# Eight filler products between a small MLP and the first slice of x are left out

## The chip, the cores and the metric

The kernel runs on the eight cores of one Trainium2 chip, four on each of two dies. Every core works on its own eighth of the batch, with the same program; no core waits for another. The time of a run is the device time of the slowest core, in microseconds (us). The engines are PE (matrix products; PEld is its weight load), DVE, ACT and POOL (elementwise work), and SP, which here issues every transfer (DMA). A product reads two tiles in SBUF and adds into a bank of PSUM.

## The reference

Two layers, each a mixing over the 64 channels followed by a map along the 1024 positions, both added to x (64 batches of 64 x 1024, float32):

```
h   = gelu(gelu(cond @ W0 + b0) @ W1 + b1)            # small MLP, 128 wide
att = softmax(h @ W2 + b2)                            # 8 weights per batch
y   = einsum(att, weight) applied to x over channels, plus att @ bias_k
G   = softmax of the 16 best of 64 scores (y @ Wr.T)
x1  = x + 2 * ((y @ A.T) * G) @ B                     # rank 64*16 = 1024
c   = grouped 9-tap convolution of x1 + cond @ c_weight.T + fside
out = x1 + c @ (qw * sw).T + bias
```

A core holds 8 batches as four tiles of 128 rows (2 batches x 64 channels) by 1024 positions.

## The kernel before

Nothing in it is scheduled by a planner: the order on every engine is the order in which its block of code is written, and semaphores tie the engines together. Operands of the long products are split into a leading part and a rest, so one float32 product is done as three passes.

The work runs in this order. **Start.** SP issues the loads: the MLP's weights, then eight slices of x with the first half of A (`xa`, 128 positions each), the second half of A (`a1`), A in another layout (`an`), later B (`b`), x itself and the quantized weight (`q`). PE runs five filler products (`keep_clock(5)`, L832: 128x512 in bf16, from a tile that DVE sets to one, into a bank that is cleared by its next real user), then the MLP's two products of 8 columns (L966, L968), between which ACT applies the first gelu (L388). Then come the eight filler products of the change. After them `step(c)` multiplies slice c of x by slice c of A (L837, twelve products of 512 columns for a slice, four for each of the three passes, each pass behind a semaphore of its own). ACT prepares the leading parts (`xa_lead`, L394 and L395), DVE the rests (`xa_rest`, L542 and L545).

**Between the steps.** Behind `step(1)` stand the MLP's last products (L975, L979), for whose result DVE waits (softmax, L681) before it makes the rests of slice 3 and all that follows. ACT's second half of A (`a_lead`, L404) waits for `step(c)` to be done with the tile that it overwrites. SP's loads of `an` and `a1` wait for the raw slots, which are free when DVE has made the rests.

**Behind step 7.** ACT copies the four results out (`p_lead`, L414) and sums the rows of `an` (`row_sum`, L409); each sum frees a slot, into which SP loads a part of B. ACT casts B (`b_lead`, L430), and the exponential of the gates (L500) stands behind two of these casts. DVE makes the gates and a rest (`p_lo`, L577), for which PE waits before `mixed(0)` (L880, L882); then follow `rest_of(2)` and `rest_of(3)` (L837, twelve or twenty-four products), `mixed(1)` and `project(0)` (L892, L893, L897), which needs all eight parts of B. Parts 4 to 7 of B are loaded into the slots of parts 0 to 3 when DVE has made their rests (`b_lo`, L615). From there to the end PE runs three more projections, four convolutions (L932, L937) and four products with the quantized weight (L959).

Of the kernel before, what the change touches and what calls it, by code (L numbers as in the profile page):

```python
# [21 lines left out]
def adaln_ffn_core(nc, x, xa, mlp, rowvec, mixk, wr, a1, an, b, q, conv_taps, sw, bias, out):  # L22
    f32, f32r, bf16, i32 = mybir.dt.float32, mybir.dt.float32r, mybir.dt.bfloat16, mybir.dt.int32
    ALU, ACT, AX = mybir.AluOpType, mybir.ActivationFunctionType, mybir.AxisListType

    P = 128
    T, _, L = x.shape
    NG, CG = 4, 16
    C = NG * CG
# [31 lines left out]
    with ExitStack() as ctx:  # L61
# [766 lines left out]
        def _(pe):  # L828
            def keep_clock(n):

                for _ in range(n):
                    pe.matmul(ps[:, P1[0], :], filler[:, 0:P], filler[:, :], start=True, stop=True)  # L832
# [7 lines left out]
            def step(c):  # L840

                for part in range(3):
                    if part == 0:
                        pe.wait_ge(a0_hi_sb, c + 1)
                    elif part == 1:
                        pe.wait_ge(x_lo_sb, c + 1)
                    else:
                        pe.wait_ge(a0_lo_sb, c + 1)
                    for t in range(T):
                        last = hidden_part(P0[t], c, t, part, c == 0, c == LC - 1)  # L850
                        if c == LC - 1 and part == 2:
                            last.then_inc(p_ps, 1)
                if c < LC - 1:
                    last.then_inc(step_ps, 1)
# [111 lines left out]
            pe.matmul(ps[:, SMALL, MLP:MLP + NB], mlp_sb[:, W0:W0 + HID], mlp_sb[:, EMB:EMB + NB], start=True, stop=True).then_inc(hid_ps, 1)  # L966
            pe.wait_ge(hid_sb, 1)
            pe.matmul(ps[:, SMALL, MLP + NB:MLP + 2 * NB], mlp_sb[:, W1:W1 + HID], h_mlp[:, 0, :], start=True, stop=True).then_inc(hid_ps, 1)  # L968
            keep_clock(8)
            step(0)  # L970
            step(1)
            pe.wait_ge(consts, 2)
# [158 lines left out]
```

## Time and profile before

| | us |
|---|---|
| five runs | 187.97, 188.58, 188.63, 187.60, 175.54 (median 187.97) |
| the profiled execution | 177.81 |
| its span on the slowest core, core 7 | 176.0 |
| spans of the eight cores | 168.8 to 176.0 |

```profile
span 176.0 us, 2092 instructions; the slowest of 8 cores (168.8 to 176.0 us)
PE 161.4 (92%) x781; PEld 119.9 (68%) x781; DVE 120.4 (68%) x218; ACT 66.3 (38%) x111; POOL 20.3 (12%) x20
PE   5999999999968999099797999999999999999992
PEclk9999999999996599957999999999999999999999
DMA  5899999799940007999714956306123309030121
```

The first line is the span from the first to the last instruction. The second is the busy time of each engine, its share of the span and its instructions. The others cut the span into 40 slices of 4.4 us: the busy share of PE in tenths, the granted clock of PE in tenths of full speed, and the share of the transfer engines.

### The profile page before, as it was taken

Reading aid. Unit: us, or ns where it says so; the run is one execution under the profiler, and the core shown is the slowest. Engines: PE = TensorE matmul, PEld = TensorE weight load, DVE = VectorE, ACT = ScalarE, POOL = GpSimd, SP = SyncE. Lnnn points to the kernel's source line nnn. Section 1 sums busy time; section 2 is a strip of 40 time slices with the busy share of each in tenths; the row PEclk is TensorE's granted clock in tenths of the full one; section 3 lists DMA queues with packets and bytes.
Section 4 is the critical chain, followed back from the end, with each engine's and each line's share of the span. In section 5 each row is a group of like instructions: output and inputs, shape, how many; then the busy total and the mean of one; then the engine's idle time right before and its main releaser. Section 6 shows DMA issues by size and latency. Waiting matters only on the chain.

```text
span 176.0 us, 2092 instructions; the slowest of 8 cores (168.8 to 176.0 us)
## 1 busy us (share of the span) xinstructions
PE 161.4 (92%) x781; PEld 119.9 (68%) x781; DVE 120.4 (68%) x218; ACT 66.3 (38%) x111; POOL 20.3 (12%) x20
## 2 busy tenths in 40 slices
PE   5999999999968999099797999999999999999992
PEld 2488787888846787076645556558557888898881
DVE  1453999958649719152799939997875988878411
ACT  3745667999391022322269470310310040502000
POOL 1000200000000004000040524533201400000000
PEclk9999999999996599957999999999999999999999
DMA  5899999799940007999714956306123309030121
GB/s 96 275 320 328 318 347 345 261 354 237 318 142 4 0 0 216 278 294 333 251 61 15 379 202 154 90 20 176 42 65 71 106 4 234 0 125 0 66 112 61
DMA packets 16332, 29.48 MB, mean 167 GB/s; under 512 B 1218, under 2 KB 9538, under 8 KB 16322
## 3 DMA queue, kind: packets, MB, share of 16 engines
q1 hardware_dynamic: 16322, 29.35, 55.1%
q8 instruction: 6, 0.10, 0.2%
q14 instruction: 4, 0.03, 0.1%
HBM read 25.15 MB, written 4.20 MB: 167 GB/s over the span
## 4 chain that ended last, share of the span: by engine, by line
PE 76%; DMA 11%; ACT 5%; DVE 5%; issue 1%; DVEq 0%; ACTq 0%
PE ps L837 17%; PE ps L959 17%; DMA raw<-b 11%; PE ps L897 8%; PE ps L892 8%; PE ps L893 8%; PE ps L932 5%; PE ps L832 3%; PE ps L880 3%; PE ps L937 2%; PE ps L869 2%; ACT p_hi L414 1%; PE ps L882 1%; ACT b_hi L430 1%; ACT raw L409 1%
## 5 line engine op out<-in xcount | busy, mean ns | idle before, releaser
L892 PE MATMUL ps<-b_hi,hg_hi 128*128 128x512 f32 x64 | 34.8, 543 | 2.6 <-ACT b_hi L430 1.4
L893 PE MATMUL ps<-b_hi,hg_lo 128*128 128x512 f32 x64 | 25.9, 404 | 0.0
L959 PE MATMUL ps<-q_hi,z_lo 128*128 128x512 f32 x64 | 25.2, 394 | 0.0
L959 PE MATMUL ps<-q_hi,z_hi 128*128 128x512 f32 x64 | 25.0, 391 | 0.0
L837 PE MATMUL ps<-a_hi,x_hi 128*128 128x512 f32 x64 | 23.3, 427 | 0.0
L897 PE MATMUL ps<-b_lo,hg_bf 128*128 128x512 bf16 x64 | 22.4, 388 | 0.0
L837 PE MATMUL ps<-a_hi,x_lo 128*128 128x512 f32 x64 | 21.8, 401 | 0.0
L455 ACT ACTIVATE z_hi<-z 128x512 fp32r<-128x512 f32 x8 | 4.6, 625 | 39.7 <-DVE z L653 39.7
L880 PE MATMUL ps<-agg_hl,p_hi 128*128 128x256 f32 x32 | 11.5, 458 | 6.9 <-DVE p_lo L577 6.9
L363 POOL CAST hg_bf<-hg_hi 128x512 bf16<-128x512 f32 x8 | 8.5, 1093 | 72.9 <-ACT hg_hi L438 72.9
L897 PEld LDWEIGHTS ps<-b_lo,hg_bf 128*128 128x128 bf16 x64 | 6.1, 96 | 14.9 <-issue 13.3
L892 PEld LDWEIGHTS ps<-b_hi,hg_hi 128*128 128x128 f32 x64 | 13.2, 206 | 3.9 <-ACT b_hi L430 1.8
L837 PEld LDWEIGHTS ps<-a_hi,x_hi 128*128 128x128 f32 x64 | 12.9, 206 | 3.1 <-ACT a_hi L395 0.5
L615 DVE TENSOR_TENSOR b_lo<-raw,b_hi 128x1024 bf16<-128x1024 f32 x8 | 10.1, 1270 | 6.3 <-ACT b_hi L430 6.3
L837 PEld LDWEIGHTS ps<-a_hi,x_lo 128*128 128x128 f32 x64 | 12.6, 196 | 2.7
L893 PEld LDWEIGHTS ps<-b_hi,hg_lo 128*128 128x128 f32 x64 | 12.6, 198 | 1.9
L959 PEld LDWEIGHTS ps<-q_hi,z_lo 128*128 128x128 f32 x64 | 12.0, 188 | 2.7
L430 ACT ACTIVATE b_hi<-raw 128x1024 fp32r<-128x1024 f32 x8 | 8.5, 1058 | 14.2 <-DMA raw<-b 14.1
L880 PEld LDWEIGHTS ps<-agg_hl,p_hi 128*128 128x128 f32 x32 | 8.5, 264 | 7.8 <-issue 7.7
L959 PEld LDWEIGHTS ps<-q_hi,z_hi 128*128 128x128 f32 x64 | 12.0, 188 | 2.5
L367 POOL TENSOR_TENSOR xb<-xb,bias_bc 128x1024 f32<-128x1024 f32 x4 | 9.6, 2403 | 24.8 <-DVE xb L629 24.8
L932 PE MATMUL ps<-taps,runs_hi 128*128 128x256 f32 x64 | 12.5, 306 | 0.0
(127 smaller groups left out, 277.7 us busy)
## 6 DMA issues: line engine op xcount, KB each, us to landing
raw<-b SPq DMA_DIRECT2D x8, 512.0 KB, 7.2
raw<-q SPq DMA_DIRECT2D x8, 512.0 KB, 5.4
slot<-xa SPq DMA_DIRECT2D x7, 512.0 KB, 10.2
slot<-an SPq DMA_DIRECT2D x4, 512.0 KB, 17.3
raw<-an SPq DMA_DIRECT2D x4, 512.0 KB, 12.1
xb<-x SPq DMA_DIRECT2D x4, 512.0 KB, 10.1
x_phases<-x_ph SPq DMA_DIRECT2D x4, 512.0 KB, 3.9
runs<-x_phases SPq DMA_DIRECT2D x8, 256.0 KB, 4.3
```

What stands on the lines that cost most here:

```text
L363: pool.tensor_copy(hg_bf[:, cs, ts], hg_hi[:, cs, ts].bitcast(f32)).then_inc(hg_bf_sb, 1)
L367: pool.tensor_tensor(xb[:, t, :], xb[:, t, :], bias_bc[:, :], ALU.add).then_inc(x1_bias, 1)
L430: act.activation(b_hi[:, n, :], raw_of("b", n)[:, :], ACT.Copy).then_inc(b_hi_sb, 1)
L615: dve.tensor_tensor(b_lo[:, n, :], raw_of("b", n)[:, :], b_hi[:, n, :].bitcast(f32), ALU.subtract).then_inc(b_lo_sb, 1)
L832: pe.matmul(ps[:, P1[0], :], filler[:, 0:P], filler[:, :], start=True, stop=True)
L837: return pe.matmul(ps[:, bank, :], w[:, c, t * P:(t + 1) * P], v, start=(first and part == 0), stop=(final and part == 2))
L880: pe.matmul(ps[:, bank, at:at + 2 * P], p_hi[:, t, ks], agg_hl[:, t, :, :].rearrange("p u n -> p (u n)"), start=True, stop=False)
L892: pe.matmul(ps[:, X1[h], :], hg_hi[:, c, ts], b_hi[:, c, hs], start=(c == 0), stop=False)
L893: pe.matmul(ps[:, X1[h], :], hg_lo[:, c, ts], b_hi[:, c, hs], start=False, stop=False)
L897: return pe.matmul(ps[:, X1[h], :], hg_bf[:, c, ts], b_lo[:, c, hs], start=False, stop=(c == JC - 1))
L932: return pe.matmul(ps[:, Z[bt] + g // 2, at:at + 2 * P], runs_hi[:, bt * NG + g, s:s + M], taps[:, s, g, :, :].rearrange("p u n -> p (u n) ...
L959: last = pe.matmul(ps[:, Y[h], :], w[:, c, :], q_hi[:, c, hs], start=(c == 0 and part == 0), stop=(c == LC - 1 and part == 1))
```

## The change

One call in PE's block is left out: the eight filler products behind the MLP's second product. The five fillers ahead of the MLP stay, and so does the tile that they read. No semaphore is set or awaited by the fillers.

```diff
             pe.matmul(ps[:, SMALL, MLP + NB:MLP + 2 * NB], mlp_sb[:, W1:W1 + HID], h_mlp[:, 0, :], start=True, stop=True).then_inc(hid_ps, 1)
-            keep_clock(8)
             step(0)
             step(1)
             pe.wait_ge(consts, 2)
```

## Rows read from the trace of the kernel before

**Rows 1.** All cores: span and mean granted clock of each.
```profile
core 2: 168.8 us, clock 0.990
core 3: 171.2 us, clock 0.980
...
core 7: 176.0 us, clock 0.961
```

**Rows 2.** Chain that ended last, core 7: start, duration (us), engine and line.
```profile
5.02 3.43 PE ps L832 x8
8.44 6.14 PE ps L837 x24
...
30.26 2.72 PE ps L837 x12
...
37.55 0.63 ACT a_hi L404
...
42.23 7.20 DMA raw<-b
...
57.17 7.37 PE ps L837 x24
...
70.48 13.03 DMA raw<-b
83.53 1.07 ACT b_hi L430
```

**Rows 3.** Instructions in time, core 7, PE then ACT: start, duration, [idle before].
```profile
4.42 0.60 PE L968 MATMUL ps<-h_mlp,mlp_sb 128*128 128x8 f32 x2 [0.42 <-ACT h_mlp L388]
4.87 3.57 PE L832 MATMUL ps<-filler 128*128 128x512 bf16 x8
8.07 1.94 PE L837 MATMUL ps<-a_hi,x_hi 128*128 128x512 f32 x4
...
7.40 0.61 ACT L395 ACTIVATE a_hi<-slot 128x512 fp32r<-128x512 f32 x1
```

**Rows 4.** Instructions in time, first products, core 1 and then core 3.
```profile
10.05 1.31 PE L837 MATMUL ps<-a_hi,x_lo 128*128 128x512 f32 x4
11.20 1.07 PE L837 MATMUL ps<-a_lo_front,x_hi 128*128 128x512 f32 x4
...
8.08 1.20 PE L837 MATMUL ps<-a_hi,x_hi 128*128 128x512 f32 x4
```

**Rows 5.** Waits, core 7, DVE and SP: waiter, waited for, us, times, longest.
```profile
DVE l_max L681 <- PE ps L979: 3.9, 1, 3.9
...
SPq L291 <- DVE a_lo_front L551: 4.9, 2, 2.6
```

**Rows 6.** PE's first product behind the pause near 51: cores 7, 3, 2.
```profile
53.67 0.36 PE L880 MATMUL ps<-agg_hl,p_hi 128*128 128x256 f32 x1 [2.51 <-DVE p_lo L577]
...
53.16 0.35 PE L880 MATMUL ps<-agg_hl,p_hi 128*128 128x256 f32 x1 [2.74 <-DVE p_lo L577]
...
52.59 0.36 PE L880 MATMUL ps<-agg_hl,p_hi 128*128 128x256 f32 x1 [1.29 <-DVE p_lo L577]
```

**Rows 7.** Busy time of stretches behind it, cores 7 and 3, PEclk the granted clock.
```profile
core 7: us, PE busy (x) PEld busy (x) DVE busy (x) ACT busy (x) POOL busy (x), PEclk, DMA share, GB/s
54.00:58.00 4.00, 4.00 (x19) 3.19 (x18) 4.00 (x10) 0.00 (x0) 0.00 (x0) 0.51 0.02 4
58.00:62.00 4.00, 4.00 (x13) 3.15 (x12) 2.67 (x5) 0.00 (x0) 0.00 (x0) 0.64 0.00 0
...
54.00:58.00 4.00, 4.00 (x24) 3.31 (x24) 4.00 (x12) 0.00 (x0) 0.00 (x0) 1.00 0.01 4
```

**Rows 8.** Chain that ended last, cores 0 and 2, around that pause.
```profile
52.97 0.36 PE ps L880
...
56.21 6.02 PE ps L837 x24
...
54.73 5.53 PE ps L837 x24
...
76.19 1.06 ACT b_hi L430
```

## The prediction

> **What bounds the kernel.** I read the cores first [rows 1]: the time is that of core 7, with 176.0 us and a mean clock of 0.961, where core 2 with the same program and more clock, 0.990, takes 168.8. So the clock of PE decides which core is last. Then the chain of waits of core 7 [rows 2], from the change to the end. The eight fillers run from 5.02 to 8.45, 0.43 us each, and they are on the chain: the first twenty-four products on x follow at once, then PE never rests to 37.55, where ACT takes over, and behind ACT the loads of B (42.23). Then come a pause of PE, products up to 64.54, elementwise work, the last load of B (70.48, 13.03 long) and its cast at 83.53. What follows that cast lasts 92.5 us to the end of the span on core 7 (176.0 - 83.5) and 92.6 on core 2 (168.8 - 76.2) [rows 1, 2, 8]. So a delay or gain counts if it reaches that cast.
>
> Now the start [rows 3]. Fillers take 0.43 us for 512 columns, which is the lower level of PE's clock, 1.2 GHz; a product on x later takes 2.72 / 12 = 0.227 [rows 2], the upper level, 2.4 GHz. The page's clock line reads 9 in these first slices too; here I go by the durations. ACT has cast the first slice of A at 8.01, so without fillers PE could start at 8.07, the start that the row gives, instead of 8.45. PE would then stand still from 5.02 to 8.07.
>
> **The change, part by part.** *Removed:* eight products and their weight loads, 3.43 us, of which 5.02 to 8.07 lies beside ACT's preparation of slice 0, and 0.37 us is on the path. Gain: 0.37 us. The weight loads lie under products and are worth nothing by themselves; were they not covered, PE would show gaps between the fillers, and it shows none. ACT's and SP's first instructions wait for no filler, so the slice comes no earlier.
>
> *Moved: the rise of the clock.* The 24 products of steps 0 and 1 take 6.14 us [rows 2]. At 0.227 each they would take 5.45; the excess of 0.69 is 3.4 products at 0.429 instead of 0.227, so on core 7 the clock rose at 8.44 + 3.4 x 0.429 = 9.9, which is 5.0 us after PE's unbroken stretch began at 4.87 [rows 3]. On core 3 the first four products on x take 1.20 us already [rows 4], so there it rose near 8.1, 3.2 us after the same start; on core 1 the second four still take 1.31 and only the third 1.07 [rows 4]. What PE did before 4.87, five fillers with a pause of 0.42 at the MLP, had raised it on none of these. The stretch that I take away leaves a stillness of 3.05 us, longer than 0.42, so I let the same time run from 8.07: rise at 8.07 + 5.0 = 13.1 on core 7. Before that 5.0 / 0.429 = 11.7 products fit, the other 12.3 take 2.8, and the end of step 1 lies at 15.9 instead of 14.58: **1.3 us late**, the earlier start included. Core 3 gives the same: 3.2 us at the low level hold 7.5 products, the other 16.5 take 3.7, and the end is 15.0 instead of about 13.6 (8.1 + 24 x 0.227). Bounds: if the clock rises at 9.9 as now, 4.3 products are slow and the end is 14.4, a gain of 0.2; if all 24 stay slow, it is 8.07 + 24 x 0.429 = 18.4, a loss of 3.8. I take 1.3, since the stretch from 4.87 with the small pause ahead of it is the nearest row.
>
> *Does it pass on?* PE has no idle time to 37.55 that could take it up. DVE waits 3.9 us for the MLP's last product [rows 5] and makes the rests of slices 3 to 7 after that, so DVE shifts too, and with it SP, whose loads wait for these rests (4.9 us) [rows 5]. ACT at 37.55 waits for step 7. So 1.3 us reach the loads of B and the pause of PE near 51. Its two ends move alike: its beginning by PE's own work, its end by ACT, B and the gates. I count all of it; the smallest that could pass, were a load the last to arrive, is nothing.
>
> *Moved: the pause, and what the clock does behind it.* The pause lasts 2.51 us on core 7, 2.74 on core 3, 1.29 on core 2 [rows 6]. Core 7's clock fell behind it, to 0.51 and 0.64 over the next two stretches of 4 us; core 3, with the longer pause, kept 1.00 [rows 7]. So the length of the pause does not settle it; the moment at which it lies does. The price: from PE's first product behind the pause to the end of `rest_of(3)` core 2 needs 54.73 + 5.53 - 52.59 = 7.7 us, core 0 9.3, core 7 10.9 [rows 2, 6, 8]: 0, 1.6 or 3.2. By the rows alone, a delay that moves everything alike would leave each core its price, and the sum were + 1.3. The Trainium skill, "TensorE: Matmul & The Clock Gate", section "What's actually happening", says that the hardware which sets the clock runs freely and is not reset when a kernel starts; by that the pause, moved by 1.3 us, meets other moments, and cores that paid may not pay, and the other way round. Core 3 beside core 7 is in agreement with it; no row shows the same core with a moved pause. I take the prices as dealt anew. Core 7 already carries the highest price seen, so its own part can only fall, by 0 to 3.2; but the slowest of eight will again be one that pays. I take - 1.0, about a third, as the value between the two ends.
>
> *Behind the last cast of B* nothing changes: 92.5 us.
>
> **Sum:** + 1.3 - 1.0 = + 0.3 us. The profiled execution took 177.81 (176.0 of span and 1.8 around it), so it would be 178.1. It is not at the median: of the five runs four lie at 187.60 to 188.63 and one at 175.54, near the profiled one. The difference is carried to the median: 187.97 + 0.3 = **188.3 us**.
>
> **Rivals.**
> 1. *The delay passes, the prices stay.* + 1.3: 179.1 profiled, 189.3 at the median. For it: everything behind 37.55 hangs on step 7. Against it: cores 3 and 7.
> 2. *The fall disappears on the slow cores.* 1.3 - 3.2 = - 1.9: 175.9 profiled, 186.1. For it: core 7 owes its last place to this fall. Against it: of eight cores one that now pays nothing is likely to pay.
> 3. *Nothing is lost at the start*, because the five fillers and the MLP count after all: - 0.2, 187.8. Against it: with all of that ahead of them the eight fillers still took 0.43 each [rows 3].
> 4. *Slower by over 2%: the clock misses the whole of steps 0 and 1.* Right behind step 1 stand the tiny products of the MLP, of 8 and 32 columns; if a late rise meets these, it comes only with step 2. + 3.8: 181.6 profiled, 191.8. It decides where the third group of four, the one on `a_lo`, of step 1 still takes 0.43 a product. A price of 1.6 on top of a delay of 2 would do the same. Against it: the slowest start shown, core 1's, had its first full four at 11.20 [rows 4], 6.3 us after the stretch began; even that from 8.07 would leave some of the 24 fast.
> 5. *Faster by over 2%:* rivals 2 and 3 together, - 0.2 - 3.2 = - 3.4, with a last load of B nearer to core 2's; 174.2 profiled, 184.4. Needs two unlikely things.
>
> One page speaks against the change outright: the Trainium skill, same page, section "Why this matters for your kernels", advises to keep TensorE busy without a break for the full clock. By it alone the sum is rival 1's, since it speaks for the start and leaves the falls as they are.
>
> **Chances.** Forecast 0.40; rival 1 0.23; rival 2 0.14; rival 3 0.07; rival 4 0.10; rival 5 0.06. What a measurement of this kernel can tell from no change is about 2%, 3.6 us. Forecast and rivals 1 to 3 lie within it: 0.84; slower 0.10; faster 0.06. The likeliest case's own range is 186.1 to 189.3, rivals 2 and 1. But the five runs show two levels 12.4 us apart for one program, and a new median can lie on either; so the range goes from 174.8 (175.54 - 0.7) to 190.6 (188.63 + 2.0).
>
> **What would show each step.** Start: the first product on x at 8.07 with PE idle from 5.0; fours that begin 1.7 us apart, and 0.9 apart only from 11 to 14 us on; the end of step 1 at 15.9 on a core like 7. Passing on: ACT's copy behind step 7 near 38.9 instead of 37.55. Prices: the granted clock of 54 to 62 on all cores, and a first-to-last time of 7.7, 9.3 or 10.9. End: last cast of B to the end, 92.5. The prediction is wrong if the groups of step 1 are fast as early as now, if PE idles between 16 and 37, or if the highest price rises above 3.2.

## The result and the profile after

The changed kernel takes 190.31 us (median of six runs, 189.87 to 190.87), the kernel before beside it 188.08 (median of ten). The ratio is given as 1.0766 with a 95% interval of 1.0669 to 1.0864, with the verdict unclear; I forecast no change with 0.84. The time lies in my range, and slower, the direction of the ratio, was one to which I gave 0.10. The ratio divides the mean of three of the changed kernel's runs (190.29, 190.33, 190.01) by that of three of the ten before (175.54, 177.21, 177.27), and these are unlike: in all six runs of the changed kernel some cores have a mean granted clock of 0.83 (0.81 over most of the span in the trace below), and in the three before, by their times, none did. (The cores of these ten runs are not listed; in the listings of the experiments every run of 187.7 us or more has such cores, and no run of 182.0 or less has.) The other seven runs before have times with such cores and a mean of 188.80. The six of the changed kernel have a mean of 190.33, so like against like the change cost 1.5 us, 0.8%, and the other 12 of the 13.5 us in the ratio belong to the 0.81. Nine more executions of the changed kernel, listed with the result, all have such cores too; with them the mean is 190.84, and the difference 2.0 us.

The page of the changed kernel; the lines are those that were shown of before:

```profile
span 188.5 us, 2076 instructions; the slowest of 8 cores (168.6 to 188.5 us)
PE 176.9 (94%) x773; PEld 133.7 (71%) x773; DVE 120.1 (64%) x218; ACT 66.0 (35%) x111; POOL 20.3 (11%) x20
PE   6399999999999995989999999999999999999992
PEclk9999988888888888568888888888888888888889
DMA  6999998892850069996059482242224071110211
```

The eight products are gone (781 to 773). The second digit of PE's line is now 3, the stillness ahead of slice 0. The clock line, almost all 9 before, reads 8 from the sixth slice to the last but one, but for two slices (5 and 6) behind a pause of PE of 2.06 us. The cores, whose rows of before are [rows 1]:

```profile
core 0: 187.1 us, clock 0.831
...
core 2: 171.3 us, clock 0.980
core 3: 170.6 us, clock 0.970
core 4: 168.6 us, clock 0.988
...
core 7: 188.5 us, clock 0.828
```

Two kinds of cores run one program: 0, 1, 6 and 7 at 0.83, with 187.1 to 188.5 us, and 2 to 5, which with 168.6 to 171.7 us lie at the better end of before's eight (168.8 to 176.0). Core 7's stretches, PEclk being the third figure from the end, say when it happens:

```profile
20.00:22.00 2.00, 2.00 (x10) 1.65 (x10) 1.82 (x7) 2.00 (x5) 0.00 (x0) 1.00 1.01 317
22.00:24.00 2.00, 2.00 (x12) 1.17 (x11) 2.00 (x5) 0.20 (x2) 1.04 (x1) 0.86 0.96 334
24.00:26.00 2.00, 2.00 (x8) 1.69 (x9) 2.00 (x4) 2.00 (x5) 0.30 (x1) 0.81 1.04 342
...
178.00:182.00 4.00, 4.00 (x17) 3.34 (x16) 0.75 (x1) 0.00 (x0) 0.00 (x0) 0.81 0.17 66
```

PE is busy without a break around the fall from 1.00 to 0.81, and 0.81 then stays, but for the two slices just named, to the last products. Core 7's PE at the start, which answers to [rows 3]:

```profile
4.43 0.60 PE L968 MATMUL ps<-h_mlp,mlp_sb 128*128 128x8 f32 x2 [0.42 <-ACT h_mlp L388]
7.94 2.08 PE L837 MATMUL ps<-a_hi,x_hi 128*128 128x512 f32 x4 [2.92 <-ACT a_hi L395]
...
13.23 1.42 PE L837 MATMUL ps<-a_hi,x_hi 128*128 128x512 f32 x4
...
15.41 1.08 PE L837 MATMUL ps<-a_lo_front,x_hi 128*128 128x512 f32 x4
16.42 0.40 PE L974 MATMUL ps<-rowvec_sb,ones 1*128 1x32 f32 x2
```

The first product starts at 7.94 behind 2.92 us of idle time. Fours take 1.9 us until the one at 13.23, in which the clock rises, and 1.1 behind it; step 1 ends at 16.42 instead of 14.58. The end of the chain on core 7, and on core 4, which kept its clock:

```profile
84.14 1.07 ACT b_hi L430
```

```profile
38.66 1.95 ACT p_hi L414 x4
42.71 5.30 DMA raw<-b
48.03 1.06 ACT b_hi L430
...
76.14 1.06 ACT b_hi L430
```

Core 7's last cast of B starts at 84.14 instead of 83.53 [rows 2], 0.6 us later. From it to the end pass 188.5 - 84.1 = 104.4 us instead of 92.5, 11.9 more: nearly the whole 12.5 lies there, in work that the change doesn't touch, at 0.81. Core 4 needs the old 92.5 (168.6 - 76.1).

### The profile page after: what moved, and what is told of

The parts are those of the page before. It is cut to its first block, busy times and chain, and to the rows that moved or that the text cites. A ratio compares the mean times of both kernels' runs of the same rounds, so it can differ in the third digit from the quotient of the medians.

```text
span 188.5 us, 2076 instructions; the slowest of 8 cores (168.6 to 188.5 us)
## 1 busy us (share of the span) xinstructions
PE 176.9 (94%) x773; PEld 133.7 (71%) x773; DVE 120.1 (64%) x218; ACT 66.0 (35%) x111; POOL 20.3 (11%) x20
## 4 chain that ended last, share of the span: by engine, by line
PE 86%; DMA 6%; ACT 3%; DVE 3%; issue 1%; ACTq 0%
PE ps L837 24%; PE ps L959 18%; PE ps L897 9%; PE ps L892 8%; PE ps L893 8%; DMA raw<-b 6%; PE ps L932 5%; PE ps L880 2%; PE ps L937 2%; PE ps L869 2%; PE ps L832 1%; PE ps L882 1%; DVE hg_lo L608 1%; DVE b_lo L615 1%; ACT L457 1%
## 5 line engine op out<-in xcount | busy, mean ns | idle before, releaser
L892 PE MATMUL ps<-b_hi,hg_hi 128*128 128x512 f32 x64 | 39.2, 612 | 1.2 <-ACT b_hi L430 1.2
L893 PE MATMUL ps<-b_hi,hg_lo 128*128 128x512 f32 x64 | 28.4, 444 | 0.0
L959 PE MATMUL ps<-q_hi,z_hi 128*128 128x512 f32 x64 | 27.5, 430 | 0.0
L959 PE MATMUL ps<-q_hi,z_lo 128*128 128x512 f32 x64 | 27.5, 429 | 0.0
L897 PE MATMUL ps<-b_lo,hg_bf 128*128 128x512 bf16 x64 | 25.8, 443 | 0.0
L837 PE MATMUL ps<-a_hi,x_lo 128*128 128x512 f32 x64 | 23.9, 437 | 0.0
L892 PEld LDWEIGHTS ps<-b_hi,hg_hi 128*128 128x128 f32 x64 | 15.2, 237 | 2.5 <-ACT b_hi L430 1.7
L893 PEld LDWEIGHTS ps<-b_hi,hg_lo 128*128 128x128 f32 x64 | 14.6, 228 | 2.6
L837 PEld LDWEIGHTS ps<-a_hi,x_lo 128*128 128x128 f32 x64 | 14.1, 220 | 2.8
L667 DVE SCALAR_TENSOR_TENSOR xb<-ps,sw_bc,xb 128x512 f32<-128x512 f32 x8 | 6.0, 749 | 12.8 <-PE ps L959 12.8
L625 DVE SCALAR_TENSOR_TENSOR x_ph<-ps,xb 128x512 f32<-128x512 f32 x8 | 8.5, 1063 | 8.8 <-PE ps L897 8.8
L880 PE MATMUL ps<-agg_hl,p_hi 128*128 128x256 f32 x32 | 10.9, 443 | 2.1 <-DVE p_lo L577 2.1
```

What stands on the lines that cost most here:

```text
L625: dve.scalar_tensor_tensor(out=x1_ph[:, :, h * HALF // PH:(h + 1) * HALF // PH].rearrange("p h m -> p m h"), in0=ps[:, X1[h], :].rearrange ...
L667: dve.scalar_tensor_tensor(out=xs, in0=ps[:, Y[h], :], scalar=sw_bc[:, 0:1], in1=xs, op0=ALU.mult, op1=ALU.add).then_inc(y_sb, 1)
L837: return pe.matmul(ps[:, bank, :], w[:, c, t * P:(t + 1) * P], v, start=(first and part == 0), stop=(final and part == 2))
L880: pe.matmul(ps[:, bank, at:at + 2 * P], p_hi[:, t, ks], agg_hl[:, t, :, :].rearrange("p u n -> p (u n)"), start=True, stop=False)
L892: pe.matmul(ps[:, X1[h], :], hg_hi[:, c, ts], b_hi[:, c, hs], start=(c == 0), stop=False)
L893: pe.matmul(ps[:, X1[h], :], hg_lo[:, c, ts], b_hi[:, c, hs], start=False, stop=False)
```

## The experiments

Two questions are open: what the change costs with the 0.81 set aside, and whether leaving the fillers out brings it. Of the second, the theory is that the changed start decides whether cores fall to 0.81; its rivals are that the fillers themselves lead to the fall, so that without them it comes less, and that it comes by the chip and the hour, whatever the kernel. "With a pair" is a run that has cores at 0.81 to the end: wherever cores were listed with it, both cores of one of the pairs 0-1, 2-3, 4-5 and 6-7 had it, never one alone. Every session has the kernel before beside it.

**First session: how many fillers.** Nothing is changed in the first kernel; the second is the changed one.

> The kernel before itself, eight fillers. Theory A (the fillers keep the clock from falling to 0.81 of full speed near 22 us): fewer than half of its executions have a core pair at 0.83 mean clock, and the share is clearly below that of the kernel without fillers. Theory B (which pairs of cores fall to 0.81 is chance, the same for both kernels): about as many executions with such a pair as without fillers, 8 or more in 10. In both: a span of 186 to 188 us on a core at 0.83, 168 to 176 us on one at 0.97 or more. If its trace holds such a pair, the fall comes 8 to 12 us after the clock's rise.

> The changed kernel itself, no fillers. Theory A: a pair at 0.83 in every execution or nearly so, 189.9 to 191 us. Theory B: as often as with eight fillers. In both, cores that keep the clock take 168 to 173 us, no more than with fillers, since the 1.3 us of the later start go into the pause near 51, which shrinks from 1.3 to 2.7 us to under 1.

```diff
-            keep_clock(8)
+            keep_clock(4)
```

> Four fillers instead of eight: they end at 6.6 us, and PE stands still for 1.4 us before the first slice. Theory A: a share of executions with a pair at 0.81 between those with eight and with none. Theory B: the same share as both. Start: the clock rises between 7.7 and 14 us, later than with eight on some cores.

```diff
-            keep_clock(8)
+            keep_clock(16)
```

> Sixteen fillers: the clock rises under the fillers on nearly all cores, they end near 11 us, and the first slice starts there at full clock; the end of step 1 near 16.3, as late as without fillers (15.9). Theory A: the smallest share of executions with a pair at 0.81. Theory B: the same share. If the share is that of the kernel without fillers, what counts is neither number nor chance but how late the dense products start against the other engines' work.

| | us, median | against before |
|---|---|---|
| before, 23 runs | 176.04 | |
| eight, as before | 176.13 | 1.002 [0.9954, 1.0087] |
| none | 177.05 | 1.0071 [1.0014, 1.0128] |
| four | 177.36 | + 1.3 us |
| sixteen | 178.13 | + 2.1 us |

No run of these has a pair, so leaving the fillers out does not bring one by itself: 0 of 14. But 0.81 comes here too, for a while, on most cores. In the changed kernel's core 0:

```profile
20.00:24.00 4.00, 4.00 (x21) 2.81 (x19) 3.82 (x11) 2.25 (x5) 0.97 (x1) 0.92 0.97 324
24.00:28.00 4.00, 4.00 (x16) 3.38 (x16) 3.96 (x7) 2.82 (x6) 0.37 (x1) 0.81 1.02 327
...
56.00:60.00 4.00, 4.00 (x26) 3.09 (x25) 4.00 (x7) 1.55 (x2) 0.00 (x0) 0.98 0.02 4
```

Under this, none costs 1.0 us, a little, but with an interval that leaves out 1, and sixteen 2.1; for four and sixteen no ratio is given. Sixteen raise the clock at 8.0 to 10.9, but the first product on x then starts only at 9.8 to 11.1.

**Second session: the start moved in both directions.** The changed kernel again; seven fillers; one filler put between the two products of the MLP, so that PE stands still less; and one filler in all ahead of slice 0.

> The changed kernel once more, in case the chip is one on which pairs of cores stay at 0.81 to the end. There, theory A (leaving the fillers out brings this on): a pair at 0.83 mean clock in all executions, and in clearly fewer of the kernel before's. Theory B (the chip, and chance, decide): in equal shares of both. On a chip without such pairs both theories give + 1.0 us over the kernel before (1.0014 to 1.013 of it).

```diff
-            keep_clock(8)
+            keep_clock(7)
```

> Seven fillers: they end at 8.02, when the cast of the first slice ends (8.01), instead of 8.45. Theory 'the unbroken stretch counts' (the fillers lift the clock): the clock rises as before, the first product starts up to 0.4 us sooner, the time is equal or 0.2 us less. Theory 'every filler counts': between the times of eight and four, + 0.3 us.

```diff
             pe.matmul(...MLP:MLP + NB...)
+            keep_clock(1)
             pe.wait_ge(hid_sb, 1)
```

> Eight fillers as before and one more between the two products of the MLP, which fills PE's pause of 0.42 us there. Theory 'a pause sets the rise back': PE now works without a pause from 1.46, the clock rises up to 3.4 us sooner, between 4.5 and 8 instead of 7.7 and 11, the fillers end sooner and step 1 ends near 13.5 on all cores: 0.3 to 1.0 us less than the kernel before. Rival (the pause is too small to matter): the rise stays at 7.7 to 11 us and the time is that of the kernel before or 0.2 us more.

```diff
-            keep_clock(5)
+            keep_clock(1)
...
-            keep_clock(8)
```

> No fillers between the MLP and the first slice, and one instead of five ahead of the MLP. Theory 'only the unbroken stretch counts': the rise and the time are those of the changed kernel (11 to 14 us; + 1.0). Rival (the first five count too): the rise is later still on some cores, and the time 0.3 to 1 us more than the changed kernel's.

| | runs with a pair | their mean, us | mean without |
|---|---|---|---|
| before | 14 of 23 | 189.12 | 178.03 |
| none | 5 of 6 | 190.51 | 176.01 (one run) |
| seven | 9 of 14 | 189.42 | 178.20 |
| bridge | 5 of 12 | 189.01 | 178.25 |
| one in all | 3 of 6 | 190.0 | 176.09 |

The 12 us are in the kernel before as well. Among runs with a pair the two kernels with the late rise lose 0.9 and 1.4 us; among runs without one they gain about 2 (one in all: 0.9882 [0.9814, 0.9949], three runs; none has a single run, and no ratio is given). Seven fillers change nothing, 0.9999 [0.9939, 1.0058]. The bridge raised the clock at 5.7 to 7.5 on five of eight cores and gained nothing, 1.0028 [0.9982, 1.0075]. In its trace step 1 ends at 14.10 in the mean of the cores, only 0.2 us ahead of before, since the first product on x still starts at 7.93 or later, behind ACT's cast. Its core 1, PE's start and the pause, shows the rest:

```profile
8.70 1.20 PE L837 MATMUL ps<-a_hi,x_hi 128*128 128x512 f32 x4 [1.54 <-ACT a_hi L395]
...
54.43 0.55 PE L880 MATMUL ps<-agg_hl,p_hi 128*128 128x256 f32 x1 [3.40 <-DVE p_lo L577]
```

The first four take only 1.20 us, but PE pauses for 3.40 us near 51, longer than in any row of before [rows 6], and finds its clock fallen: 0.55 a product instead of 0.36. On all eight cores of this trace the pause is 2.05 to 3.67 us long, and the clock in 54 to 58 is 0.50 to 0.67. What is won at the start is waited for later.

**Third session: the pause filled.** To ask the fall behind the pause by itself, eight fillers are put into the pause, behind a wait that DVE has already met by then; and three kernels from above again.

> The changed kernel a third time. If pairs of cores stay at 0.81 on this chip: theory A (leaving the fillers out brings the lasting fall on) expects it in 8 of 10 executions or more and in clearly more pairs than with fillers; theory B (chance) in the share of the kernel before, about 6 of 10. In executions without such a pair: 176 us, 2 less than the kernel before; in those with one 190.5, 1.4 more. If this chip has none and the clock stays at 1.00, 2 less; if 0.81 comes in stretches between 20 and 57 us, 1 more.

```diff
             rest_of(1, range(LC))
+            pe.wait_ge(p_lo_sb, T)
+            for _ in range(8):
+                pe.matmul(ps[:, P0[0], :], filler[:, 0:P], filler[:, :], start=True, stop=True)
             pe.wait_ge(agg_lo_sb, T)
```

> The kernel before with its eight fillers, and eight more in PE's pause near 51 us (in a bank that is free there). Theory 'the changed kernel is faster where nothing falls to 0.81 because its pause is too short for the clock to fall': here too the clock keeps 1.00 over 54 to 62 us, and executions without a 0.81 pair take 1.5 to 3 us less than the kernel before, 175 to 176.5. Rival (the gain comes from the start or from the loads): the time stays at the kernel before's, 178. On cores at 0.81, which have no pause, the eight fillers lie on the path: + 2.1 us.

> Sixteen fillers: the clock is up when the first slice starts, but it starts 2 to 2.5 us later. Theory 'any late start shortens the pause': the pause near 51 is under 1.3 us on most cores, few cores fall behind it, and executions without a 0.81 pair take 176 to 177, less than the kernel before's 178. Rival (it is the missing fillers that gain): 178 to 180, as on the chip with short stretches at 0.81 (+ 2.1).

> One filler ahead of the MLP and none behind it, again: 176.1 in executions without a 0.81 pair, 190 in those with one, if the reading of the first time holds; on a chip with short stretches at 0.81 + 1 us like the changed kernel. Share of executions with a lasting pair: theory A as high as for the changed kernel, theory B as for the kernel before.

Here 16 of 17 runs before have a pair (mean 188.84, the other 175.69), none of 6 of the changed kernel (mean 174.63), one of 6 with sixteen fillers (the others 175.26), none of 6 with one (175.13), and 14 of 14 with the filled pause (mean 190.58). The ratios of 0.92 that come out of this compare runs with pairs and without, and say nothing on the start. The theory that the late start brings the pairs falls here a second time.

Cores of the filled pause, first core 0, with the clock kept, then the chain of core 4, at 0.81:

```profile
51.06 1.67 PE L1022 MATMUL ps<-filler 128*128 128x512 bf16 x7
53.12 0.35 PE L880 MATMUL ps<-agg_hl,p_hi 128*128 128x256 f32 x1 [0.38 <-DVE p_lo L577]
```

```profile
47.09 9.52 PE ps L837 x36
56.60 2.12 PE ps L1022 x8
60.90 6.38 PE ps L837 x24
```

On core 0 the fillers stand in the pause, and the clock stays at 1.00 behind it; so it does on five of the six cores without 0.81 (core 7, which still paused for 1.92 us, fell to 0.76). Core 4 has no pause. There the fillers stand on the path and take 2.12 us, and the cores with 0.81 have a mean span of 187.8 against 186.2 before.

**Fourth session: the first again, on another chip.**

> The changed kernel once more, in a further execution of the same four kernels. So far pairs at 0.81 to the end came in 15 of 15 executions with 7 of 10 for the kernel before, in 0 of 14 with 0 of 23, in 5 of 6 with 14 of 23, and in 0 of 6 with 16 of 17. Theory C (a late start of the dense products avoids the lasting fall): fewer than for the kernel before, on any chip that has it. Theory B (each chip has its own trigger, not ordered by the start): the share may go either way, and only like compared with like holds: 1 to 2 us less without a pair, 1.4 more with one.

> Sixteen fillers, start 2 us late with the clock up. Theory C: few executions with a lasting pair, as for the changed kernel. Theory B: no order. Without a pair 175 to 176, with one 190.5.

> Early start as before, eight fillers in the pause near 51. Theory C: as many executions with a lasting pair as the kernel before. Without a pair on any core 1 to 2 us less than the kernel before (the clock keeps 1.00 behind the pause), with one 1.6 more.

> The kernel before itself, for its trace. If it holds a pair at 0.81: the fall comes 4 to 12 us after the clock's rise, at 12 to 21 us, sooner than the 21.7 to 22.5 of the changed kernel, and the pause near 51 is gone on these cores.

Before has no pair in 35 runs (mean 177.45), and 0.81 comes for a while, as in the first session. None: 1 of 14 with a pair, the others 178.26, 1.0065 [1.0023, 1.0107]. Sixteen: 1.0052 [1.0017, 1.0087]. The filled pause: 2 of 12 with a pair, the others 1.0012 [0.9973, 1.005]. The kernel before, run once more under a label of its own: 0.9972 [0.9936, 1.0009]. The cost of 0.7% is there again, and the filled pause gains nothing here, where in the trace of eight fillers no core falls below 0.81 behind it. In the trace of the changed kernel two cores did: cores 5 and 6, behind pauses of 1.51 and 1.55 us, have a clock of 0.61 and 0.59 in 58 to 62, while eight fillers' cores 4 and 7 paused for 1.62 and 1.88 and kept 1.00. Leaving the fillers out doesn't always spare a core the fall.

**Fifth session: both kernels traced where pairs fall.**

> The changed kernel, last time. On a chip with passing stretches at 0.81: 0.6 to 0.7% over the kernel before, and no lasting pair or one in 14. On a chip with lasting pairs: 1 to 2 us less in executions without one, 1.4 more in those with one; theory B gives no direction for their share, theory C fewer than for the kernel before.

> The kernel before itself beside it: its own ratio within 0.5% of 1, and its share of lasting pairs that of the kernel before's executions, so that the spread between two rows of one kernel is seen.

None: 7 of 7 with a pair, mean 190.55. Eight, in both lots, 14 of 19 with a pair, means 189.09 and 188.94. The difference is 1.5 us once more; the ratio given for none, 1.073 [1.0567, 1.0892], again has no like runs to compare with. The theory of some of the expectations that a late start avoids the pairs falls with these 7 of 7. The chain of core 3, at 0.83 in both traces, first with eight fillers and then with none:

```profile
8.45 6.49 PE ps L837 x24
14.93 0.33 PE ps L975 x2
...
58.48 6.38 PE ps L837 x24
64.89 0.61 ACT p_hi L414
...
82.47 1.07 ACT b_hi L430
```

```profile
8.03 8.16 PE ps L837 x24
16.19 0.33 PE ps L974 x2
...
59.82 6.38 PE ps L837 x24
66.23 0.61 ACT p_hi L414
...
83.95 1.07 ACT b_hi L430
```

Row by row from the end of step 1 the delay is 1.26, 1.34, 1.34 and 1.48 us, and the spans are 186.5 and 187.9. This is the change on a core at 0.81: it has no pause near 51 that could take anything up, and all of it reaches the end.

On the cores that kept the clock, the first product behind the pause: core 4 with eight fillers, core 0 with none, and the stretch behind it:

```profile
53.29 0.55 PE L880 MATMUL ps<-agg_hl,p_hi 128*128 128x256 f32 x1 [2.81 <-DVE p_lo L577]
...
54.00:58.00 4.00, 4.00 (x17) 3.15 (x17) 3.74 (x11) 0.00 (x0) 0.00 (x0) 0.50 0.01 4
```

```profile
53.07 0.35 PE L880 MATMUL ps<-agg_hl,p_hi 128*128 128x256 f32 x1 [1.01 <-DVE p_lo L577]
...
54.00:58.00 4.00, 4.00 (x23) 3.37 (x23) 4.00 (x11) 0.00 (x0) 0.00 (x0) 1.00 0.00 0
```

The end of the pause stays, its length goes from 2.81 to 1.01, and the clock behind it is 1.00 instead of 0.50. Over the four traces of the changed kernel with undisturbed cores, that is cores never at 0.81 (24 cores), and the two of eight fillers (12 cores):

| | eight, 12 cores | none, 24 cores |
|---|---|---|
| the pause begins, mean | 50.95 | 52.76 |
| it ends, mean | 53.07 | 53.47 |
| its length | 1.17 to 2.92, mean 2.12 | 0.24 to 1.71, mean 0.71 |
| cores whose clock fell in 54 to 58 | 6 | 0 |

## Why the prediction was wrong

**The start was right.** PE starts at 7.94 on core 7 (8.07 forecast), the rise, worked out from the durations, comes at 11.0 to 14.1 on the eight cores instead of 7.7 to 10.5, and step 1 ends at 15.86 in the mean instead of 14.32: 1.5 us late, where I said 1.3. Rival 3 falls with it, since the five fillers and the MLP ahead count for nothing behind 2.9 us of stillness. So does rival 4: the last four of step 1 take 1.08 us.

**"Its two ends move alike" failed.** On cores without 0.81 the pause begins 1.8 us later and ends 0.4 later. Its end hangs on the loads of B, and I took their 7.20 us [rows 2] as a length that moves along. In 42 to 46 of core 5, first before and then after, the DMA share (second from the end) reads

```profile
42.00:44.00 2.00, 2.00 (x10) 1.61 (x10) 1.91 (x12) 1.69 (x4) 0.00 (x0) 1.00 0.90 206
44.00:46.00 2.00, 2.00 (x10) 1.65 (x9) 1.81 (x15) 1.28 (x3) 0.00 (x0) 1.00 0.99 343
```

```profile
42.00:44.00 2.00, 2.00 (x17) 1.88 (x16) 1.72 (x3) 2.00 (x5) 0.00 (x0) 1.00 0.29 106
44.00:46.00 2.00, 2.00 (x12) 1.71 (x12) 1.39 (x7) 1.88 (x4) 0.00 (x0) 1.00 0.47 109
```

Before, the transfer engines are full when B is asked for: 0.90 to 1.12 in 42 to 44 on cores 2, 4, 5 and 7. After, B is asked for later, they have room (0.55 on core 2, 0.29 on core 5, though 0.94 on core 4), and a load takes 5.3 or 5.4 us on cores 4 and 5 instead of 6.0 to 7.2 on cores 2, 4 and 7 before. Over the 12 and 24 cores of the last table, B is asked for first at 41.1 and then at 42.8, the share in 42 to 44 is 0.98 and 0.70 in the mean, the median load takes 6.95 and 5.95 us, and the first cast of B starts at 47.3 and 47.9: of 1.7 us, 0.6 are left. That the room shortens the load is what these means point to; it is not shown, for core by core the share does not order the loads (in the third session core 5 has 0.20 and a load of 6.38, core 1 1.00 and 5.26), and no kernel here asked it by itself. The chain of waits names a load, not what the load waits for, and I did not read the DMA share beside it. My bound, "were a load the last to arrive, is nothing", had this case, and I set it aside.

**The prices went the way I said, by more, and for another reason.** I took - 1.0 out of 0 to - 3.2 with moments dealt anew. Not one of the 24 undisturbed cores paid, with a pause that had become short (1.71 us at most); the filled pause and the bridge, one shortening it and one lengthening it, point the same way. The moment has a part all the same: with eight fillers the six that fell had paused for 1.73 to 2.81 us, and three that paused for 2.60 to 2.92 did not fall. The Trainium skill, "TensorE: Matmul & The Clock Gate", section "What's actually happening", has the hardware that sets the clock run freely; these nine pauses agree with that, and it was not what decided here. With the delay mostly absorbed and no price paid, runs without a pair gain 1 to 2 us (third session 174.63 against 175.69, second 176.01 against 178.03; one run each on one of the sides, so a sign and a size, no more). The gain is in the slowest core: the longest undisturbed span falls from 178.5 to 174.6 in the second session, 175.8 to 174.2 in the third and 176.4 to 173.2 in the fifth, but the mean of the undisturbed cores goes from 173.3 to 171.8, from 170.7 to 170.9 and from 171.5 to 171.0. That is rival 2's sign, its - 1.9 at most.

**"The difference is carried to the median" failed, and it made the result.** My sum stood on a profiled execution without a pair, 177.81 us. Four of five runs shown were 10 us above it, and I added + 0.3 to their median as if they were the same execution, only slower. They have other last cores: at 0.81, without the pause near 51, so that nothing is absorbed and no price can be saved. On those the sum is step 1's delay alone: the + 1.3 measured + 1.4 to + 1.5 in three sessions (2.0 in that of the result with all fifteen executions), and the - 1.0 measured nothing. With the mean of the runs that have a pair, 188.80 + 1.3 would have given 190.1, which is rival 1's sum at the right base. "Behind the last cast of B nothing changes: 92.5" held on the cores without 0.81, and not where it decides: about 104.

**What stays open** is whether the change alters how often a pair falls. Shares by session, none against eight: 15 of 15 against 7 of 10 (every execution listed with the result counted for the changed kernel), 0 of 14 against 0 of 37, 5 of 6 against 14 of 23, 0 of 6 against 16 of 17, 1 of 14 against 0 of 45, 7 of 7 against 14 of 19. The first and the third session exclude that none always brings it, the result, the second and the fifth that none prevents it. That it hangs on chip and hour alone is what is left, but the third session's 0 of 6 beside 16 of 17 does not look like it, and nothing here shows the cause. As the medians stand, 1.0766 is a comparison of runs with and without a pair, and 1.5 us, or 0.8%, is what the change did.

No kernel here beats the one before throughout: seven fillers, the bridge and, without a pair, the filled pause come out equal.

## What to carry over

When runs of one program lie at two levels, find out what the upper level is, on which cores, and make the sum on that core: a delay that a pause absorbs on one core passes whole on another that has no pause. Before a delay is passed on through a transfer, read the DMA share beside it: here a load asked for 1.7 us later, with more room, took 1.0 us less. A clock that rises earlier is worth something only if no later wait takes it back, and a longer wait can cost the clock a second time, as on all eight cores of the bridge.

## What was not expected of the hardware

The granted clock has a third value here beside 1.2 and 2.4 GHz: 0.81 of 2.4. It came while PE had been at full clock and busy without a break: on cores 0, 1, 6 and 7 of the changed kernel at 21.65 to 22.5 us, 8 to 10 us after the rise, and as early as 13.0 in the trace of the filled pause. In four of the six sessions, that of the result counted, it stayed in most or many runs to the end of the products, near 182 us, and the run ends some 12 us later; in two it mostly came and went between about 15 and 59 us; and the chip listed under one number did the one in the first session and the other in the fifth.

The Trainium skill, "TensorE: Matmul & The Clock Gate", section "Seeing it yourself", tells of a peak-current limit that takes a whole die to 13/16 of the clock, 0.8125, once three of its cores run dense products, and holds it while the load lasts. The level agrees with 0.81, and so does the long hold on core 7. The whole die does not: cores 0 and 1 have 0.831 and 0.834 in the result's own trace, cores 2 and 3 of the same die 0.980 and 0.970. Nor do three busy cores suffice: all eight run this program, and in the trace of the changed kernel of the third session none has less than 0.975. Here the measurement decides: it fell by pairs of cores.
